# Fused four-layer graph network: attention's k multiplied ahead of q, and copied in two halves

**Profiler page.** The page is one execution under the profiler, slowest core; times in us unless marked ns, Lnnn a source line. Parts: engine busy times, 40 slices in busy tenths (PEclk is TensorE's granted clock), DMA queues, the critical chain, the costliest instruction groups (busy, mean ns, idle before and its releaser), DMA issues.

```text
span 393.1 us, 9369 instructions; the slowest of 8 cores (390.3 to 393.1 us)
## 1 busy us (share of the span) xinstructions
PE 358.6 (91%) x3206; PEld 318.9 (81%) x3206; DVE 270.6 (69%) x738; ACT 209.9 (53%) x464; POOL 215.2 (55%) x413
## 2 busy tenths in 40 slices
PE   8878899998999988999999999888999999999950
PEld 4767788896888878999999998877889898898930
DVE  3537789689998977977776777556356574647684
ACT  3734756575664654454547565554474645344322
POOL 7044645447566353444445566557556464657775
PEclk9989999999999999999999999999999999999995
DMA  7960403303202113112121211333022000001102
GB/s 186 231 183 40 110 5 80 112 3 109 64 8 63 27 26 86 27 44 86 27 86 26 86 27 28 97 92 96 3 74 67 17 8 13 8 14 49 36 21 80
DMA packets 21119, 24.04 MB, mean 61 GB/s; under 512 B 11344, under 2 KB 18000, under 8 KB 21072
## 3 DMA queue, kind: packets, MB, share of 16 engines
q1 hardware_dynamic: 21072, 23.44, 22.3%
HBM read 18.62 MB, written 1.57 MB: 51 GB/s over the span
## 4 chain that ended last, share of the span: by engine, by line
PE 68%; DVE 12%; issue 7%; POOL 6%; ACT 4%; DMA 1%; SPq 0%; DVEq 0%; POOLq 0%; ACTq 0%
PE bank L483 46%; PE bank L562 3%; PE bank L763 3%; PE bank L694 3%; PE bank L677 3%; PE bank L517 3%; PE bank L566 3%; DVE w_lo L1057 2%; PE bank L649 2%; POOL attn_work L1535 2%; DMA w_raw<-in_weights 1%; DVE denom L1091 1%; DVE stats L1112 1%; ACT hidden_or_k L963 1%; DVE zstats L1146 1%
## 5 line engine op out<-in xcount | busy, mean ns | idle before, releaser
L483 PE MATMUL bank<-w_hi,xt_hi 128*128 128x384 f32 x240 | 87.3, 364 | 1.0 <-DVE w_lo L1064 0.7
L483 PE MATMUL bank<-xt_hi,w_hi 128*128 128x256 f32 x288 | 82.8, 288 | 0.0
L483 PE MATMUL bank<-w_hi,xt_lo 128*128 128x384 f32 x240 | 81.0, 338 | 0.0
L483 PE MATMUL bank<-w_lo,xt_hi 128*128 128x384 f32 x240 | 80.9, 337 | 0.0
L483 PE MATMUL bank<-xt_lo,w_hi 128*128 128x256 f32 x288 | 79.8, 277 | 0.0
L483 PE MATMUL bank<-xt_hi,w_lo 128*128 128x256 f32 x288 | 79.7, 277 | 0.0
L1535 POOL TENSOR_TENSOR attn_work<-attn_work,vec 128x384 f32<-128x384 f32 x32 | 34.3, 1095 | 47.3 <-ACT attn_work L879 47.3
L1049 DVE TENSOR_TENSOR xt_lo<-bank,xt_hi 128x384 fp32r<-128x384 f32 x48 | 26.5, 552 | 47.3 <-ACT whole_inputs L816 37.4
L483 PEld LDWEIGHTS bank<-xt_hi,w_hi 128*128 128x128 f32 x288 | 54.1, 188 | 3.2 <-issue 3.1
L483 PEld LDWEIGHTS bank<-xt_lo,w_hi 128*128 128x128 f32 x288 | 54.1, 188 | 0.0
L483 PEld LDWEIGHTS bank<-xt_hi,w_lo 128*128 128x128 f32 x288 | 54.1, 188 | 0.0
(11 more groups left out here) (138 smaller groups left out, 771.0 us busy)
## 6 DMA issues: line engine op xcount, KB each, us to landing
w_raw<-in_weights SPq DMA_DIRECT2D x18, 576.0 KB, 4.2
v_in<-v_kept_tile SPq DMA_DIRECT2D x64, 49.5 KB, 2.0
vec<-in_vectors SPq DMA_DIRECT2D x6, 288.0 KB, 5.0
normed<-in_x SPq DMA_DIRECT2D x8, 192.0 KB, 9.9
edges<-in_adj SPq DMA_DIRECT2D x48, 32.0 KB, 1.8
out<-normed SPq DMA_DIRECT2D x8, 192.0 KB, 1.9
vec<-in_vectors SPq DMA_DIRECT2D x2, 480.0 KB, 6.1
vec<-in_vectors SPq DMA_DIRECT2D x4, 192.0 KB, 6.6
```

The costliest lines, as they stand in the source:

```text
L483: last = nc.tensor.matmul(outp, l(c), r(c), start=(c == 0 and k == 0), stop=(c == C - 1 and k == 2))
```

**Timings so far.**

| | us |
|---|---|
| median of 3 runs | 393.42 |
| lowest, highest | 392.88, 394.09 |
| the profiled execution | 394.87 |
| its span on the slowest core (core 2) | 393.1 |
| spans of all 8 cores | 390.3 to 393.1 |
| TensorE, VectorE, ScalarE, GpSimd busy in it | 358.6, 270.6, 209.9, 215.2 |

**Task.**

```python
x = layernorm(x + L0(x, adj))   # two directed graph-convolution layers
x = layernorm(x + L1(x, adj))   # attention, bias 2*adj on the scores
x = layernorm(x + L2(x, adj))   # attention, masked by adj, q and k with biases
x = layernorm(x + L3(x, adj))   # two relational layers

# L1 and L2, in short
q, k, v = x @ Wq (+ bq), x @ Wk (+ bk), x @ Wv + bv          # per head
scores = q @ k.T * scale + bias_from(adj)
out = softmax(scores) @ v                                     # L1: then @ Wo.T + bo
```

**Change tried.** TensorE multiplies k in the even step and q in the odd one (`qk_batch_at`), each at the place in PSUM that the step's parity had before. q's product in the odd step waits for the whole copy of k of the same pair, k's product in the even step for the copy of the previous pair's q. On ScalarE `keep` becomes `keep_q` and `keep_k`: in the even step, where q's copies stood, ScalarE copies k's first half (r = 0); in the next odd step it copies the second half (r = 1) right behind the copies of the turned probabilities, and q at the end, where k's copies stood. The first relational product waits for the last copy of q where it waited for that of k.

```diff
--- before.py
+++ after.py
@@ -358,6 +358,10 @@
                     if 0 <= s < RUN + LAG[STAGES[stage]]:
                         body(s, item)
 
+        def qk_batch_at(s, item):
+
+            return 1 - s % 2, item(2 + s % 2)
+
         def batch_at(s, item):
 
             return s % 2, item(2 + s % 2)
@@ -723,21 +727,21 @@
                         transpose_x(item(0))
                     if fill:
                         score(item(4))
-                    m, n = batch_at(s, item)
+                    m, n = qk_batch_at(s, item)
                     if n is not None:
                         pe.wait_ge(*xt_lo_ready.upto(n + 1))
                         if n % PAIRS == 0:
-                            weights_split(n // PAIRS, m)
-
-                        if m == 1:
-                            pe.wait_ge(*qk_kept[0].upto(n + 1))
-                        elif qk_kept[1].has(n - 1):
-                            pe.wait_ge(*qk_kept[1].upto(n - 1))
+                            weights_split(n // PAIRS, 1)
+
+                        if m == 0:
+                            pe.wait_ge(*qk_kept[1].upto(n + 1))
+                        elif qk_kept[0].has(n - 1):
+                            pe.wait_ge(*qk_kept[0].upto(n - 1))
                         else:
                             pe.wait_ge(*logits_ready.upto(n - 1))
-                        if m == 1 and ctx_summed.has(n - 1):
+                        if m == 0 and ctx_summed.has(n - 1):
                             pe.wait_ge(*ctx_summed.upto(n - 1))
-                        feature_major(TWO_AT[m], n, m).then_inc(qk_ready[m].sem, 2)
+                        feature_major(TWO_AT[1 - m], n, m).then_inc(qk_ready[m].sem, 2)
                     if item(5) is not None:
                         mix(item(5))
                     if item(6) is not None and item(6) // PAIRS == 2:
@@ -781,7 +785,7 @@
                         elif m_out[1].has(first - 1):
                             pe.wait_ge(*m_out[1].upto(first - 1))
                         else:
-                            pe.wait_ge(*qk_kept[1].upto(first - 1))
+                            pe.wait_ge(*qk_kept[0].upto(first - 1))
                         feature_major(TWO_AT[m], first, m).then_inc(m_ready[m].sem, 2)
                     if item(3) == LAST:
                         value(LAST, 0, LIN_BANK)
@@ -936,34 +940,37 @@
                         nc.scalar.activation(probs[:, 2 * first:2 * end], shifted[:, 2 * first:2 * end],
                                              ACT.Exp, scale=SCALE[n // PAIRS]).then_inc(probs_ready[k].sem, 1)
 
-                def keep(n, m):
-
-                    act.wait_ge(*qk_ready[m].upto(n + 1))
+                def keep_q(n):
+
+                    act.wait_ge(*qk_ready[0].upto(n + 1))
                     act.wait_ge(small_in, 32)
-                    buf, of = n // 2 % 2, flat_bank[:, TWO_AT[m]:TWO_AT[m] + 2 * D]
-                    if m == 0:
-                        to = q_in[:, buf].rearrange("p c j i -> p (c j i)")
-                        if n // PAIRS == 2:
-                            last = nc.scalar.activation(to, of, ACT.Copy)
-                        else:
-                            for c in range(C):
-                                part = slice(c * 2 * P, (c + 1) * 2 * P)
-                                last = nc.scalar.activation(to[:, part], of[:, part], ACT.Identity,
-                                                            bias=bias_col[:, 0, c:c + 1])
+                    of = flat_bank[:, TWO_AT[1]:TWO_AT[1] + 2 * D]
+                    to = q_in[:, n // 2 % 2].rearrange("p c j i -> p (c j i)")
+                    if n // PAIRS == 2:
+                        last = nc.scalar.activation(to, of, ACT.Copy)
                     else:
-                        act.wait_ge(*xt_ready.upto(PAIRS + PAIRS // 2 - 1 if buf == 0 else RUN - 1))
-                        act.wait_ge(k_rows_ready, 1)
-                        of = of.rearrange("p (c x n) -> p c x n", c=C, n=N)
-                        for r in range(2):
-                            if n // PAIRS == 2:
-                                last = nc.scalar.activation(k_in[:, buf, :, :, r], of, ACT.Identity,
-                                                            scale=pair_rows[:, r:r + 1])
-                                continue
-                            for c in range(C):
-                                last = nc.scalar.activation(k_in[:, buf, c, :, r], of[:, c], ACT.Identity,
-                                                            bias=k_bias_rows[:, r, c:c + 1],
-                                                            scale=pair_rows[:, r:r + 1])
-                    last.then_inc(qk_kept[m].sem, 2)
+                        for c in range(C):
+                            part = slice(c * 2 * P, (c + 1) * 2 * P)
+                            last = nc.scalar.activation(to[:, part], of[:, part], ACT.Identity,
+                                                        bias=bias_col[:, 0, c:c + 1])
+                    last.then_inc(qk_kept[0].sem, 2)
+
+                def keep_k(n, r):
+
+                    buf = n // 2 % 2
+                    act.wait_ge(*qk_ready[1].upto(n + 1))
+                    act.wait_ge(*xt_ready.upto(PAIRS + PAIRS // 2 - 1 if buf == 0 else RUN - 1))
+                    act.wait_ge(k_rows_ready, 1)
+                    of = flat_bank[:, TWO_AT[0]:TWO_AT[0] + 2 * D].rearrange("p (c x n) -> p c x n", c=C, n=N)
+                    if n // PAIRS == 2:
+                        last = nc.scalar.activation(k_in[:, buf, :, :, r], of, ACT.Identity,
+                                                    scale=pair_rows[:, r:r + 1])
+                    else:
+                        for c in range(C):
+                            last = nc.scalar.activation(k_in[:, buf, c, :, r], of[:, c], ACT.Identity,
+                                                        bias=k_bias_rows[:, r, c:c + 1],
+                                                        scale=pair_rows[:, r:r + 1])
+                    last.then_inc(qk_kept[1].sem, 1)
 
                 def take_heads(n):
                     act.wait_ge(*ht_ready.upto(n))
@@ -975,6 +982,9 @@
                 def body(s, item):
                     if item(5) is not None:
                         keep_probs_t(item(5))
+                    m, n = qk_batch_at(s, item)
+                    if m == 0 and n is not None:
+                        keep_k(n, 1)
                     take_weights(split_at(1, s))
                     if item(7) is not None:
                         finish(item(7))
@@ -982,9 +992,11 @@
                         take_hi(item(0))
                     if item(4) is not None:
                         exponentials_of_heads(item(4))
-                    m, n = batch_at(s, item)
                     if n is not None:
-                        keep(n, m)
+                        if m == 1:
+                            keep_k(n, 0)
+                        else:
+                            keep_q(n)
                     if item(5) is not None and item(5) // PAIRS == 2:
                         take_heads(item(5))
                 return body
```

**Estimate beforehand.** TensorE was taken as the bound, waiting for ScalarE's copies in even steps. Gains of 3.22 us less 0.34, 0.49 and 0.03 leave 2.36, so 393.42 becomes 391.06, said as 391.1; range 389.9 to 392.8.

**After the run.** Run time went down by 0.51%.

| | before | after |
|---|---|---|
| median of 7 runs each, us | 393.42 | 391.54 |
| ratio after / before, 95% interval | | 0.9949 (0.9930 to 0.9968) |
| the profiled execution, us | 394.87 | 391.27 |
| spans of the 8 cores, us | 390.3 to 393.1 | 386.8 to 389.5 |

The median of the other six is 391.41 us: the kernel became 2.0 us faster, with an interval of 1.3 to 2.8 us. Where the quotient of two medians differs from the ratio given with them, it lies within that ratio's interval. 391.1 had been forecast, between 389.9 and 392.8.

The account below looks back on a forecast made before the run.

Parts of the forecast that it names:

- The bound: Second attention layer: k's six copies delay the turned probabilities' copy, so TensorE waits 1.46 us before score(28), 1.62 before score(30).
- What k's leaving gives: End of odd steps, q's three copies replacing k's six: 1.52 us gained at score(28), 1.70 at score(30), together 3.22.
- What the first half costs: End of even steps, three k copies instead of q's: 0.28 us more on ScalarE, a new wait of 0.34 at score(29).
- What the second half costs: Odd steps, q product waits for k's second half: hidden in steps 25 to 29, new wait of 0.49 us in step 31.
- The margin in step 29: q product of step 29: k's second half is ready at 238.43, product at 238.55, so hidden by 0.12 us.
- step 31 itself: Score(29) to score(30) on TensorE: an unhindered step of 7.64 us, plus the q product's wait of 0.49.
- Step 17: q product released 0.29 us later; most falls into TensorE's own wait of 0.26 at 133.74, net loss 0.03.
- all of the wait goes: Rival, steps 30 and 31: earlier exponentials and a second half slipping in beside the score gain 3.2 us, 390.2; chance 0.14.
- the hand-over uses the gain up: Rival, at score(31): something tied to its own time lengthens that wait, 393.4 or anything down to the forecast; chance 0.12.
- the wait for the second half spreads: Rival, q product in odd steps: dearer halves, gain gone from 0.6 us more each, 396.2 us at 1.0 more; chance 0.06.
- Carrying it to the end: Behind score(30) everything hangs on TensorE's pace, 93.00 busy of 93.00 us, so the gain should remain at the end.

**Why the prediction was right, and where it was off.**

**The bound.** That the gaps at score(28) and score(30) come from the length of k's six copies is shown by leaving half of them out: 1.36 us less in each of the two steps, 2.7 together, and the time fell by 0.8% (0.55 to 1.06%, or 2.2 to 4.2 us).

**What k's leaving gives.** 1.52 was forecast for score(28); the step became 8.94 - 7.42 = 1.52 shorter.

**What the first half costs.** 0.34 at score(29) was forecast from an exponential 4.42 us after the score. The trace has 248.23 - 243.81 = 4.42, and the step grew from 7.64 to 7.98. Half of k and the two relational input copies make this wait together: with the two copies moved away (and VectorE's rest with them) it vanished.

**What the second half costs.** 0.49 at the q product of step 31 was forecast. The product starts 1.37 us after the score, where 0.82 is its unhindered place: 0.55. The three k copies ended 1.52 after their start, where 1.47 had been taken. The margin in step 29 was forecast as 0.12, and it is (with 0.14 for the way to TensorE) 237.21 - 237.12 = 0.09. Of k's copies one takes 1.36 / 3 = 0.45 us from start to start (235.48 to 236.84 is 1.36), as the row of before had it. The estimate of 0.49 us from the figures of the Trainium skill (ScalarE: Activation LUTs, What ACT_TABLE_LOAD costs) does not hold for these: it is 0.04 us too long. So the wait of step 31 is a term that was mis-sized, by 0.06 us. A second one is step 31 itself, taken as 7.64 us without the wait: the q product took 3.34 us from its start to mix, where that of step 30 took 3.27, so score(29) to score(30) came out at 8.27 us and not at 8.13. (Three of the eight cores needed only 8.16 or 8.17.) The forecast of score(28) to score(30), 16.1 us, came out at 16.25.

**Step 17.** The product was forecast 0.29 us later and came 0.35 later: 0.59 us after the input's turning (128.07 to 128.66) where it was 0.24 (129.91 to 130.15). A wait that was there anyway took it up whole: the value product's wait of 0.26 is gone, and the time from the input's turning to score(16) is 5.56 us in both kernels. So nothing of the 0.03 forecast was lost.

**The rivals.** That all of the wait goes is refuted by the two new waits. That the hand-over uses the gain up is refuted by the wait at score(31): 1.60 before and after. That the wait for the second half spreads did not happen. Its price was tried with the second half alone in the second attention layer: at three copies more the gain is gone and the kernel is 0.9% slower than before, with waits at the q products of steps 25, 27, 29 and 31, which the rival names. The prediction took a gap to cost its own length and no more; that holds for the waits up to 1.62 us of the kernels before and after, but not for the one of 1.85 us, behind which the clock fell.

**Carrying it to the end.** From score(31) to the last instruction it is 121.83 us on the slowest core, and was 121.84, so what is gained at score(31) is gained at the end. The sum forecast 2.36 us; the trace has 2.24 and the medians 2.0, with an interval of 1.3 to 2.8, too wide to tell the two mis-sized terms apart from scatter.

**What to carry to other kernels.**

Where an engine that isn't the bound writes out a long and a short result in turn, as ScalarE does here, the bounding engine can wait for it in every other step although there is room on average. Here the long copy was cheaper in two pieces, one on each side of the work that is waited for, and reordering alone mostly moved the wait. To see whether the second piece fits, take from the rows the end of the work it follows, its length, the way to the other engine, and the place of the first instruction that needs it, in every step of the pipeline, since the steps at a hand-over have less room than those in the middle. The waits that such a change leaves name the next copy to move.

**What the runs showed of the hardware.**

Waits of TensorE of 1.46 to 1.63 us, each by itself between busy stretches, left the granted clock at 1.00 in the kernel before, in the changed one and with k undivided. A wait of 1.85 us, with one of 0.27 shortly ahead, was followed on six cores of eight by stretches of 2 us at a granted clock of 0.50 to 0.62, and there it cost some 1.5 us more than on the other two. With k's second half behind the input's copy, the wait of 1.46 us in step 19 begins 1.4 us after the end of one of 1.27: there five cores of eight lost 1.3 to 1.6 us more than the three others, while waits of the same 1.46 in steps 21 and 23, with nothing ahead, cost none of them that. In the same run the waits of 2.04 and 2.17 us in steps 25 and 27, with none shortly ahead, cost six and seven of the eight cores some 1.5 us more than the others. So what a wait costs in these runs went with its length and with what stood just ahead of it, and not alike on cores that run the same program; no row of the kernel before showed such a step in the price. Whether the wait of 1.85 us would have lowered the clock without the one of 0.27 ahead of it was not tried.
